# State work of a head's first and last chunk put under branches in a chunked delta-rule layer

### Which function is being tuned?

```python
state0 = jnp.zeros((q.shape[0], q.shape[2], DK, DV), jnp.float32)

def step(state, inp):
    q_t, k_t, v_t, g_t, b_t = inp
    state = state * jnp.exp(g_t)[..., None, None]
    kv_mem = jnp.einsum('bhkv,bhk->bhv', state, k_t)
    delta = (v_t - kv_mem) * b_t[..., None]
    state = state + k_t[..., None] * delta[..., None, :]
    out = jnp.einsum('bhkv,bhk->bhv', state, q_t)
    return (state, out)
```

### Which lines change?

`unless_first` puts the query and key products with the state, and what reads them on ScalarE and VectorE, under a branch that is false in slot 0 of lap 0. There `dl` becomes minus `vt`, and `os` a copy of the products of L458. `unless_last` does the same to the products for the new state and to its update in slot 3 of lap 1. The counts that the waits compare with follow: seven state events a head in place of eight. Two waits of TensorE, on `d_kd` and on `a_o1`, are left out. The other slots hold no branch of this kind.

```diff
+        def with_state(loop, r):
+            return loop[0] * (NC - 1) + loop[1] * RING + r
+        def only(eng, condition, do):
+            if isinstance(condition, bool):
+                if condition:
+                    do()
+            else:
+                with eng.If(condition):
+                    do()
+        def unless_first(eng, loop, r, do):
+            if r == 0:
+                only(eng, loop[1] > 0, do)
+            else:
+                do()
+        def unless_last(eng, loop, r, do):
+            if r == RING - 1:
+                only(eng, loop[1] < 1, do)
+            else:
+                do()
...
# TensorE
-                    pe.wait_ge(d_s, U * m3 + 1)
-                    times_state(7, 1, p_qs)
+                    def q_state():
+                        pe.wait_ge(d_s, loop[0] * (U * (NC - 1)) + loop[1] * (U * RING) + U * r + 1)
+                        times_state(7, 1, p_qs)
+                    unless_first(pe, loop, r, q_state)
...
-                    pe.wait_ge(d_kd, m1)
...
-                    times_state(5, 0, p_ks)
+                    unless_first(pe, loop, r, lambda: times_state(5, 0, p_ks))
...
-                    pe.wait_ge(a_o1, 4 * (m3 + 1))
-                    units(15, p_up, lambda u: kd[:, r3, u], lambda u: ys[:, u])
+                    unless_last(pe, loop, r, lambda: units(15, p_up, lambda u: kd[:, r3, u], lambda u: ys[:, u]))
...
# ScalarE
-                    act.wait_ge(p_ot, m3 + 1)
-                    act.wait_ge(p_qs, m3 + 1)
-                    for u in range(U):
-                        nc.scalar.activation(os_[:, u], bank(7, U, P)[:, u], ACT.Copy,
-                                             scale=si[:, r3, 2, u:u + 1]).then_inc(a_o1, 1)
+                    def q_scaled():
+                        act.wait_ge(p_ot, m3 + 1)
+                        act.wait_ge(p_qs, with_state(loop, r))
+                        for u in range(U):
+                            nc.scalar.activation(os_[:, u], bank(7, U, P)[:, u], ACT.Copy,
+                                                 scale=si[:, r3, 2, u:u + 1]).then_inc(a_o1, 1)
+                    unless_first(act, loop, r, q_scaled)
...
# VectorE
-                    dve.wait_ge(p_ks, m3 + 1)
-                    dve.wait_ge(a_vt, U * (m3 + 1))
-                    for u in range(U):
-                        nc.vector.scalar_tensor_tensor(dl[:, u], bank(5, U, P)[:, u], si[:, r3, 2, u:u + 1],
-                                                       vt[:, r3, u], ALU.mult, ALU.subtract).then_inc(d_dl, 1)
+                    def against_state():
+                        dve.wait_ge(a_vt, U * (m3 + 1))
+                        dve.wait_ge(p_ks, with_state(loop, r))
...
+                    def value_alone():
+                        dve.wait_ge(a_vt, U * (m3 + 1))
+                        nc.vector.tensor_scalar(dl[:], vt[:, r3], -1.0, None, ALU.mult).then_inc(d_dl, U)
+                    unless_first(dve, loop, r, against_state)
+                    if r == 0:
+                        only(dve, loop[1] < 1, value_alone)
...
+                    def add_state_part():
+                        dve.wait_ge(p_py, m3 + 1)
+                        dve.wait_ge(a_o1, U * with_state(loop, r))
+                        nc.vector.tensor_tensor(os_[:], os_[:], bank(14, U, P), ALU.add).then_inc(d_o, 1)
+                    def new_state():
+                        dve.wait_ge(p_up, with_state(loop, r) + 1)
...
+                    unless_first(dve, loop, r, add_state_part)
+                    def attention_alone():
+                        dve.wait_ge(p_py, m3 + 1)
+                        nc.vector.tensor_copy(os_[:], bank(14, U, P)).then_inc(d_o, 1)
+                    if r == 0:
+                        only(dve, loop[1] < 1, attention_alone)
+                    unless_last(dve, loop, r, new_state)
```

More of the change, by code:

```diff
@@ L792, in body @@
                 if do3:
-                    dve.wait_ge(p_ks, m3 + 1)
-                    dve.wait_ge(a_vt, U * (m3 + 1))
-                    for u in range(U):
-                        nc.vector.scalar_tensor_tensor(dl[:, u], bank(5, U, P)[:, u], si[:, r3, 2, u:u + 1],
-                                                       vt[:, r3, u], ALU.mult, ALU.subtract).then_inc(d_dl, 1)
+                    def against_state():
+                        dve.wait_ge(a_vt, U * (m3 + 1))
+                        dve.wait_ge(p_ks, with_state(loop, r))
+                        for u in range(U):
+                            nc.vector.scalar_tensor_tensor(dl[:, u], bank(5, U, P)[:, u], si[:, r3, 2, u:u + 1],
+                                                           vt[:, r3, u], ALU.mult, ALU.subtract).then_inc(d_dl, 1)
+                    def value_alone():
[4 more added lines that the diff above has]
+                        only(dve, loop[1] < 1, value_alone)
                     gate(m3, (r + RING - 1) % RING)
@@ L808, in body @@
                 if do3:
[L809 to L816, removed]
+                    def add_state_part():
[4 more added lines that the diff above has]
+                        dve.wait_ge(p_up, with_state(loop, r) + 1)
+                        for u in range(U):
+                            s_u = state[:, u // NV, u % NV]
+                            nc.vector.scalar_tensor_tensor(s_u, s_u, si[:, r3, 4, u:u + 1], bank(15, U, P)[:, u],
+                                                           ALU.mult, ALU.add).then_inc(d_s, 1)
+                    unless_first(dve, loop, r, add_state_part)
[5 more added lines that the diff above has]
+                    unless_last(dve, loop, r, new_state)
                 dve.wait_ge(a_ss, 4 * (m1 + 1))
```

### What does the profiler show before the change?

How to read it: one execution, slowest core, us unless ns; L and a number is a source line. 1 busy time by engine, 2 the same in 40 slices (tenths; PEclk the granted TensorE clock), 3 DMA queues, 4 the chain that set the end, 5 groups by cost and what they waited for, 6 DMA issues and landing times.

```text
span 2403.9 us, 79978 instructions
## 1 busy us (share of the span) xinstructions
PE 2341.5 (97%) x23918; PEld 1961.4 (82%) x23918; DVE 2073.8 (86%) x5470; ACT 1804.0 (75%) x6234; POOL 1703.7 (71%) x4565
## 2 busy tenths in 40 slices
PE   6899999999999999999999999999999999999996
PEld 4688888888888888888888888888888888888885
DVE  5788888888888888888888888888888888888888
ACT  3677777777777777777777777777777777777772
POOL 0777777777777777777777777777777777777774
PEclk9999999999999999999999999999999999999998
DMA  3221222212112222222222222222212222122121
GB/s 142 47 57 37 50 52 45 56 42 55 42 42 59 42 54 47 46 50 43 54 47 51 45 43 50 50 51 45 56 37 49 52 45 55 42 54 43 41 59 38
DMA packets 406908, 120.91 MB, mean 50 GB/s; under 512 B 307096, under 2 KB 384744, under 8 KB 406632
## 3 DMA queue, kind: packets, MB, share of 16 engines
q1 hardware_dynamic: 402280, 103.76, 19.7%
q10 hardware_dynamic: 4608, 16.91, 2.2%
HBM read 71.35 MB, written 44.90 MB: 48 GB/s over the span
## 4 chain that ended last, share of the span: by engine, by line
PE 91%; ACT 4%; DVE 2%; issue 1%; POOL 1%; DMA 0%; SPq 0%; POOLq 0%; DVEq 0%; ACTq 0%
PE bank L345 20%; PE bank L339 16%; PE bank L351 10%; PE bank L435 10%; PE bank L508 9%; PE bank L479 5%; PE bank L364 3%; ACT ys L584 3%; PE bank L408 3%; PE bank L425 3%; PE bank L493 3%; PE bank L396 3%; PE bank L463 2%; PE bank L500 2%; PE bank L311 1%
## 5 line engine op out<-in xcount | busy, mean ns | idle before, releaser
L973 POOL TENSOR_TENSOR tl<-tl,prod 32x14 f32<-32x14 f32 (+6 forms) x1820 | 526.2, 289 | 142.7
L969 POOL TENSOR_TENSOR prod<-lanes,tl 32x14 f32<-32x14 f32 (+6 forms) x1820 | 509.5, 280 | 132.5
L345 PE MATMUL bank<-xw,wh 128*128 (+1 forms) x2096 | 520.7, 391 | 6.8 <-DVE ckq L768 4.4
L345 PEld LDWEIGHTS bank<-xw,wh 128*128 128x128 f32 x2096 | 387.5, 190 | 73.8 <-DVE ckq L768 5.6
L768 DVE SCALAR_TENSOR_TENSOR cv<-bank,wh,cv 128x256 f32<-128x256 f32 x786 | 356.2, 481 | 96.5 <-ACT cv L579 91.8
L768 DVE SCALAR_TENSOR_TENSOR ckq<-bank,wh,ckq 128x256 f32<-128x256 f32 x786 | 344.2, 479 | 28.1 <-ACT ckq L579 11.6
L579 ACT ACTIVATE ckq<-bank,wh 128x256 f32<-128x256 f32 x262 | 124.0, 473 | 244.0 <-PE bank L345 244.0
L956 POOL TENSOR_TENSOR tl<-lanes,cst 32x256 f32<-32x256 f32 x130 | 109.1, 840 | 274.3 <-DMA lanes<-m_rows 274.3
L351 PE MATMUL bank<-state,kq 128*128 128x256 f32 x1024 | 278.0, 394 | 1.0
L435 PE MATMUL bank<-xw,wh 128*128 (+1 forms) x1048 | 260.9, 390 | 0.0
L508 PE MATMUL bank<-wo,og 128*128 128x256 f32 x1032 | 244.2, 380 | 0.9 <-DVE og L850 0.9
(11 more groups left out here) (135 smaller groups left out, 5533.6 us busy)
## 6 DMA issues: line engine op xcount, KB each, us to landing
gr<-g_rows SPq DMA_DIRECT2D x132, 256.0 KB, 3.2
m_rows<-mp SPq DMA_DIRECT2D x130, 256.0 KB
mp<-cst SPq DMA_DIRECT2D x1040, 4.0 KB, 1.8
tu<-from_lanes SPq DMA_DIRECT2D x1032, 8.0 KB, 1.7
wh<-wall ACTq DMA_DIRECT2D x16, 776.0 KB, 4.5
from_lanes<-tl SPq DMA_DIRECT2D x258, 32.0 KB
lanes<-m_rows SPq DMA_DIRECT2D x130, 32.0 KB, 1.9
wo<-wout ACTq DMA_DIRECT2D x16, 256.0 KB, 2.6
```

The lines of the kernel that those rows point to most:

```text
L345: last = nc.tensor.matmul(bank(g, NB, WIN), w[:, n, k, :], xw[:, cx, k, :, :], start=k == 0, stop=k == KT - 1)
L969: nc.gpsimd.tensor_tensor(part, bc(lanes[:, j, j + 1:], 2, j), bc(tl[:, 0, j, 0:j], 1, n), ALU.mult).then_inc(g_step, 1)
L973: nc.gpsimd.tensor_tensor(tl[:, 0, j + 1:, 0:j], tl[:, 0, j + 1:, 0:j], part, ALU.subtract).then_inc(g_step, 1)
```

### How fast was the old version?

| | before |
|---|---|
| median of 3 runs | 2405.57 us |
| profiled execution | 2405.75 us, span 2403.9 us |
| granted TensorE clock, mean | 0.993 |
| TensorE matmul busy | 2341.5 us (97%) |
| VectorE busy | 2073.8 us (86%) |
| ScalarE busy | 1804.0 us (75%) |
| GpSimd busy | 1703.7 us (71%) |
| share of TensorE in the chain that ended last | 91% |

### Did it help?

New time over old: 0.9982, so close to no change.

The changed kernel takes 2400.33 us (median of 14 runs, 2399.24 to 2402.83) against 2405.01 us before (14 runs, 2403.86 to 2405.73). The ratio is 0.9982, with a 95% interval of 0.9975 to 0.9988: 4.7 us, or 0.18%, were gained.

What follows compares the result with a forecast made beforehand. TensorE was taken to bound the kernel (busy 17.66 of 17.72 us a chunk), with tu's arrival close behind. 2405.6 - 15 + 8 = 2399 us, or 2390 if branches hide; 2395 likeliest, 8 in 10 between 2379 and 2416.

Steps and rivals of the forecast that it cites:

- Only 0.5 to 0.7 us of the first chunk's saving finds room: First chunk's state products on TensorE: of 1.74 us saved, about 0.5 plus perhaps 0.2 counts; the rest waits for tu.
- The last chunk brings mp, the next matrix to be solved, forward: Last chunk's skipped update, 0.89 us on TensorE, brings mp forward; GpSimd's solve, and so tu, follows by a few tenths only.
- The term of 0.9 us a head: Gain counted at each new head from the first and last chunks' skipped state work together: 0.9 us, 15 us in all.
- One reading behind this step: GpSimd's solve: busy 13.0 us of each chunk and waiting for its lanes for most of the rest.
- 64 branches at 0.1 to 0.15 us, 6 to 10 us: TensorE's added branches, apart from those of the skipped products: 64 at 0.1 to 0.15 us each, 6 to 10 us lost.
- the price of the loop's jump in general: The loop's own jump on TensorE: about 0.40 us (18.12 against 17.72); a forward branch should cost less.
- The way to the other side: Each of 64 branches drains TensorE for 0.4 us and VectorE's branches delay mp and tu: 2417 us; slower had chance 0.2.
- The landing time of 1.7 us: Last of the eight tu transfers ahead of the L446 products: lands 1.7 us after its issue, by the median DMA issue.

### Why was the prediction right about the limit and wrong in size?

The prediction was 2395 us, 10.6 us faster, with a range of 2379 to 2416 and a chance of 0.6 for faster by over 0.2%. Measured were 2400.33 us against 2405.01: 4.7 us, 0.18%, within the 0.2% that it gave a chance of 0.2. The range held the time, but the gain was less than half of the forecast. The step that failed is that the last chunk's saving reaches tu: it was counted with a few tenths of a microsecond a head and gave 0.1.

**The main cause.** Once a chunk TensorE forms y from `dl` and `uf`, and ahead of y it waits for tu, the solved blocks, which eight transfers bring from DRAM. The skipped work frees 2.81 us of TensorE a head, 42 to 45 us in all, but all of it lies ahead of the y products of a head's first chunk, and these cannot start before tu has landed: the stretch from the y of a head's last chunk to that of the next head's first fell by 0.69 us only, from 18.04 to 17.35. The last transfer landed 0.66 us ahead of them in the kernel before and 0.04 us ahead in the kernel after, and the change issues it hardly sooner. With half of the tu transfers left out, so that the last is issued about 2 us earlier, the changed kernel took 2384.75 us, 15.6 less, and this stretch 16.78 us; the same cut in the kernel before moved it only from 2404.65 to 2403.00, and its stretch stayed at 18.04. The change with the first chunk's work alone gained 4.0 us, with the last chunk's alone 4.0, with both 4.7.

The arrival of tu is the limit that ends last, but not the only one: 18.04 less 2.81 would be 15.23 us, and even with half of the tu transfers the stretch took 16.78. The other 1.55 us stay in TensorE's other new waits, named below.

**Only 0.5 to 0.7 us of the first chunk's saving finds room; the rest becomes a wait for tu.** Right: with the first chunk's part alone the stretch fell by 0.60 us (18.04 to 17.44), and with the whole change the gap between the last tu issue and y went from 1.91 us to 1.3. The rest went into TensorE's waits: 0.43 us for tu, with 0.44 more at the jump of the outer loop and 0.32 behind ScalarE's copy of uf, which cost nothing extra as long as tu sets the end.

**The last chunk brings mp, the next matrix to be solved, forward, and the solve follows by a few tenths; with the first chunk's part 0.9 us a head, 15 in all.** This step failed. mp began 7.25 us after y of the last chunk, 7.36 before, and the write of mp to DRAM (`m_rows`), behind which the queue issues tu, came 8.93 us after it, 9.04 before: 0.1 us, not a few tenths. VectorE lost 1.12 us of state update and waited 0.83 and 0.65 us for ScalarE's squares instead. And the output projection, next on TensorE, waited for VectorE's os, the sum of the chunk's output, so that only 0.3 of the update's 0.89 us came through: with this part alone a head fell by 0.30 us. The term of 0.9 us a head measured 0.69, at 15 passages from head to head and not 16, 10.3 us in place of 15.

One reading behind this step was off too: GpSimd does not wait for its lanes for most of the time in which it is not busy. That wait is 274.3 us in 130 chunks, 2.1 us of the 4.7 that 13.0 leaves of a chunk.

**64 branches at 0.1 to 0.15 us, 6 to 10 us.** Too dear for this kernel. What shows is 0.09 us a head, at the jump into lap 1, 1.4 us in all. With comparing branches and the same work in both arms, so that nothing is saved, the kernel took 2412.97 us against 2404.65: 0.57 us a head, 0.48 of it at the jump into a new head, which in the changed kernel falls into the wait for tu, as the prediction had said of the skipping ones. The Trainium skill, Advanced Engine Details and Errata, section Control Flow Timing, gives about 108 ns for a compare-and-branch; the 0.09 us at the lap's jump agree, the 0.48 us at the head's jump for two branches do not (with one, in the changed kernel, the step there is 0.44 us longer), and around the key product and the update TensorE's steps did not change at all. The prediction took 0.40 us (18.12 against 17.72) as the price of the loop's jump in general; that slot held the passage to a new head, and the jump inside a head cost nothing (17.72).

**A term that was missing: the price of a short stop.** The slot behind the wait for tu took 17.83 us against 17.72, 1.6 us in all. With half of the tu transfers left out it took 17.72.

**Another term that was missing: the start.** The first slot of the loop waited 2.44 us for tu, where the kernel before waited 0.21, and the first head took 143.72 us against 142.28. The last tu transfer of this slot was issued at 90.52 us, earlier than in the kernel before (91.61), but landed 3.30 us behind its issue instead of 1.72. While it was under way, from 91.64 to 92.76 us, one packet of 16 KB moved on the queue that fetches the program; in the kernel before it began at 93.86 us, behind the landing at 93.32. With the first chunk's part alone such a packet moved from 91.40 to 92.66 us, and the transfer, issued at 91.12, took 2.91 us. That the packet delays the transfer is an inference from this order in time; no run shows it by itself. In the profiled execution the granted clock then fell:

```profile
90.00:94.00 4.00, 1.56 (x8) 1.05 (x7) 2.99 (x7) 1.02 (x2) 3.15 (x11) 1.00 0.14 14
94.00:98.00 4.00, 4.00 (x48) 3.66 (x49) 0.75 (x1) 2.23 (x5) 3.21 (x11) 0.57 0.07 6
```

The rows are windows of the kernel after; the first number behind the length is TensorE's busy time, and 1.00 and 0.57 are the granted clock, near the lower of its two levels (1.2 of 2.4 GHz) for those 4 us, behind 4 us in which TensorE was busy for 1.56. The sum comes out: 15 passages from head to head at 0.69 us give 10.3, the 0.10 and 0.09 us a head take 3.0, and the start takes 2.4 (0.49 us until the first y, and 1.9 by which the first head's excess over a later one grew, from 0.2 to 2.1): 4.9 us, against 4.8 between the two spans. The 0.49 us is not clear of noise: the first y came at 92.46 to 93.37 us in the profiles of kernels that keep the first chunk's products and all tu transfers.

**The way to the other side** was 2417 us, if branches drained TensorE and delayed tu. It did not come: the new waits come from the arrival of data, and a delay of TensorE ahead of y was hidden by the wait for tu.

**The landing time of 1.7 us** for the last tu transfer held: y of the first chunk began 1.75 us after the start of that issue (0.43 + 1.32). The Trainium skill, DMA: Bandwidth & Descriptors, section Anatomy of one DMA — SWDGE (gpsimd) path, gives about 2.0 us of fixed cost whatever the size, for transfers issued by GpSimd; the trace has 1.7 us for these, which SyncE issues.

### What carries over to other kernels?

An engine that is busy 97% of the time can still be only a few tenths of a microsecond behind a second chain of work, here mp, DRAM, solve and tu; before work is taken out of it, read how long before its use each input lands (0.66 us for tu), and count the saving only up to the smallest of those. Look too at where a wait stands: y reads `uf` and `dl`, and the products that read tu start 1.09 us behind it (1228.91 and 1230.00 us in the kernel after), yet the wait for tu stands ahead of y. No run moved it, so what that would give stays open. Ask of each removed piece what it had covered: the update products had hidden the wait for os, and the state update had hidden ScalarE's squares. Comparing branches on a hardware loop's counter were free in the middle of a slot, cost 0.09 us behind the inner loop's jump, and were dear only behind the outer loop's (0.48 us). And look into the trace whether an experiment on branches still holds them: with conditions that always held, no comparison was left.

### What did the runs show of the hardware?

- The inner loop's jump cost TensorE nothing (17.72 us for the slot that holds it, as for the others), the outer one 0.32 (18.04). Comparing branches right behind them, two in a row, added 0.09 and 0.48 us, those in the middle of a slot nothing.
- A short stop had a price behind it: where y waited 0.43 us, the step to the products after the next took 1.84 us instead of 1.74, with the granted clock at 1.00. The steps behind the waits of 0.44 us for os (1.83 against 1.73) and of 0.50 us at the head's jump (1.97 against 1.87) grew by the same 0.10. What makes this 0.10 us stays open.
- The fall of the clock after the first slot's wait did not come in each execution: with the first chunk's part alone TensorE waited 2.57 us at the same place, and the granted clock of 94 to 98 us was 1.00, in one profile each.
- The transfers of tu landed 1.7 us after their issue in the median, 1.51 to 2.17 us in the kernel before. In the eight profiles four took longer than 2.2 us: 3.30 in the kernel after, 2.91 with the first chunk's part alone, 2.54 and 2.34 with work in both arms of the branches. During each of them a 16 KB packet of the program's own fetch moved.
